# A four-layer graph network on one core: bias adds, norm steps and residual sums placed on other engines

**Profiler page.** One profiled execution on the slowest core, in us unless ns is written; L12 is line 12 of the kernel. 1 busy time (PEld: TensorE's weight loads), 2 busy tenths in 40 slices (PEclk: granted clock), 3 DMA queues, 4 the chain that ended last, 5 costly groups with the idle time before them and its releaser, 6 DMA issues. The chain is left out here.

```text
span 4996.6 us, 90737 instructions
## 1 busy us (share of the span) xinstructions
PE 4563.9 (91%) x21673; PEld 3506.0 (70%) x21722; DVE 3986.5 (80%) x13147; ACT 2805.1 (56%) x6326; POOL 2476.3 (50%) x2462
## 2 busy tenths in 40 slices
PE   4999998779999999999888888888799999699998
PEld 3666664448888888888767777777566666577777
DVE  4777778979999999999859999999855555567666
ACT  1787886545555555555547777777611111366565
POOL 3555551237777777777466666666365554000000
PEclk8999996569999999999979999999899999899999
DMA  6777778954444444444468888787555554677775
GB/s 138 210 225 222 223 223 257 298 187 135 150 152 153 149 148 152 153 153 148 143 184 252 244 244 244 243 243 243 183 172 163 163 164 146 193 228 228 223 228 160
DMA packets 911233, 970.10 MB, mean 194 GB/s; under 512 B 104899, under 2 KB 867258, under 8 KB 910892
## 3 DMA queue, kind: packets, MB, share of 16 engines
q1 hardware_dynamic: 500692, 471.58, 32.9%
q10 hardware_dynamic: 327416, 315.35, 18.6%
q0 software_dynamic: 82784, 179.41, 12.3%
HBM read 654.56 MB, written 363.57 MB: 204 GB/s over the span
## 5 line engine op out<-in xcount | busy, mean ns | idle before, releaser
L1186 POOL DMA_INDIRECT nodes_near_rows<-hh_d,source_row x392 | 394.9, 1007 | 401.3 <-DVE nodes_weighted L1403 292.6
L586 POOL DMA_INDIRECT layer_xg<-in_x,edge_rows x392 | 386.7, 987 | 358.5 <-PE layer_t_ps L627 241.5
L884 POOL DMA_INDIRECT nodes_near_rows<-x_d,nodes_cur x392 | 419.0, 1069 | 238.2 <-POOL nodes_cur L879 170.8
L1542 POOL DMA_INDIRECT edges_xg<-x_d,edge_rows x392 | 372.9, 951 | 264.3 <-PE edges_x_ps L1568 172.6
L485 ACT ACTIVATE nodes_x<-nodes_outer_rows,nodes_outer_shift,nodes_outer_rstd 128x256 f32<-128x256 f32 x784 | 428.0, 597 | 61.1 <-issue 51.4
L1597 ACT ACTIVATE edges_xT<-edges_x_ps 128x512 f32<-128x512 f32 x196 | 117.1, 597 | 524.7 <-PE edges_x_ps L1568 524.7
L1806 PE MATMUL nodes_agg<-w_s,nodes_xT 128*128 128x256 f32 x1568 | 405.5, 381 | 0.0
L1004 PE MATMUL nodes_h_ps<-w_h,nodes_x2T 128*128 128x272 f32 x1568 | 392.2, 393 | 8.1 <-ACT nodes_x2T L1081 8.1
L660 PE MATMUL layer_agg<-layer_msg,layer_hot 128*128 128x264 f32 x784 | 314.2, 540 | 73.5 <-issue 65.7
L642 PE MATMUL layer_kv_ps<-w_kv,layer_xT 128*128 128x512 f32 x784 | 372.3, 597 | 1.0 <-DVE layer_made L751 1.0
L994 PE MATMUL nodes_out_ps<-w_b,nodes_hid 128*128 128x256 f32 x1568 | 371.2, 380 | 1.4 <-DVE nodes_inner_rows L925 0.8
(11 more groups left out here) (223 smaller groups left out, 12341.3 us busy)
## 6 DMA issues: line engine op xcount, KB each, us to landing
nodes_xin<-x_d SPq DMA_DIRECT2D x588, 256.0 KB, 3.8
layer_msg<-msg_d SPq DMA_DIRECT2D x392, 132.0 KB
hh_d<-nodes_hh ACTq DMA_DIRECT2D x196, 264.0 KB, 4.1
nodes_msg<-msg_d SPq DMA_DIRECT2D x392, 132.0 KB, 3.1
x_d<-layer_y ACTq DMA_DIRECT2D x196, 256.0 KB, 3.8
x_d<-nodes_x2b ACTq DMA_DIRECT2D x196, 256.0 KB, 3.5
nodes_hin<-hh_d SPq DMA_DIRECT2D x196, 256.0 KB, 3.9
x_d<-nodes_x ACTq DMA_DIRECT2D x196, 256.0 KB
```

Source lines behind the costliest of these rows:

```text
L586: gp.indirect_dma_start(out=xg[:, c % 8, k, :], out_offset=None, in_=x, in_offset=bass.IndirectOffsetOnAxis(ap=edge_rows[:, c, k:k + 1], a ...
L884: gp.indirect_dma_start(out=near_rows[:, r, h, :], out_offset=None, in_=x1_d, in_offset=bass.IndirectOffsetOnAxis(ap=cur[:, r, h:h + 1], a ...
L1186: gp.indirect_dma_start(out=near_rows[:, u % NR, h, :], out_offset=None, in_=hh_d, in_offset=bass.IndirectOffsetOnAxis(ap=source_row[:, 2 ...
L1542: gp.indirect_dma_start(out=xg[:, c % 8, k, :], out_offset=None, in_=x3_d, in_offset=bass.IndirectOffsetOnAxis(ap=edge_rows[:, c, k:k + 1] ...
```

**Old kernel.**

| what | value |
|---|---|
| time, median of 3 | 5001.02 us (4994.6 to 5005.99) |
| profiled execution: its time, its span | 4998.33 us, 4996.6 us |
| TensorE busy | 4563.9 us, 91% |
| VectorE busy | 3986.5 us, 80% |
| ScalarE busy | 2805.1 us, 56% |
| GpSimd busy | 2476.3 us, 50% |
| mean granted TensorE clock | 0.938 |

**Reference program.**

```python
x = _layernorm(x + L0(x))   # q, k, v of x; exp(clip(k[src].q[dst])) weights, segment sums over dst
x = _layernorm(x + L1(x))   # segment sum of x[src], two dense layers, norm with gamma and beta, relu
x = _layernorm(x + L2(x))   # attention over the edges and one loop per node:
    # h = x @ W; e = leaky(a_src[src] + a_dst[dst]); alpha = softmax over dst
    # y = segment_sum(h[src] * alpha) + bias + x;  L2(x) = norm(y) * ln_w + ln_b
x = _layernorm(x + L3(x))   # e = edge_attr @ We; k_j = (x@Wk+bk)[src] + e; v_j = (x@Wv+bv)[src] + e
    # alpha = softmax over dst of (x@Wq+bq)[dst].k_j;  segment_sum(v_j * alpha) + x @ Ws + bs
```

**Change tried.** In the preparation, the loads and arithmetic for layer 2's attention weights and for the split bias move into layer 0, where VectorE does one piece in each of 12 steps, and layer 0 loads its edge windows at unit 8 and later. Only layer 2's bias is still added by TensorE; layer 3's four biases are added by VectorE. In layer 2's nodes the two norms of a step share one square root, one reciprocal and one shift, the product with ln_w goes to SBUF instead of PSUM, GpSimd instead of VectorE makes the residual sum there, the ring of gathered rows is 20 long, not 16, that of one-hots 20, not 18, that of x 8, not 9, and most lags are one longer. In layer 3's nodes GpSimd makes the one-hots and the norm's factors (by a power of -1/2), and the transpose of the shares stands at the end of TensorE's step.

```diff
     def layer0(...):
-        MASKS = U0 + 6
+        MASKS, WEIGHTS = U0 + 24, U0 + 56
...
+                    if WEIGHTS <= s < WEIGHTS + 12:
+                        weights(s - WEIGHTS)
...
     def nodes2(...):
-        NR, HR, XR, WR, HOT, LATER = 16, 5, 9, 4, 18, 12
+        NR, HR, XR, WR, HOT, LATER = 20, 5, 8, 4, 20, 12
...
+                    u = at(21)                                   # GpSimd
+                    if u is not None:
+                        scaled = outer_rows[:, u % 4, :, :]
+                        gp.wait_ge(scaled_done, u + 1)
+                        gp.tensor_tensor(scaled, scaled, xin[:, u % XR, :, :], ALU.add).then_inc(outer_filled, 1)
...
                         if u >= 4:
-                            pe.wait_ge(outer["filled"], u - 3)
+                            pe.wait_ge(scaled_done, u - 3)
...
+                    if at(20) is not None or at(23) is not None: # VectorE, both norms in one
+                        b, of = two_norms(s - 1, at(20), at(23))
+                        ve.wait_ge(rooted, s - 19)
+                        nc.vector.reciprocal(rstd[:, b, of, :], dev[:, b, of, :]).then_inc(inverted, 1)
...
-                        nc.vector.tensor_tensor(in_halves(agg[u % 4]), in_halves(agg[u % 4]), both(rows["L2_gnn_ln_w"]), ALU.mult)\
+                        nc.vector.tensor_tensor(outer_rows[:, u % 4, :, :], in_halves(agg[u % 4]), both(rows["L2_gnn_ln_w"]), ALU.mult)\
                             .then_inc(scaled_done, 1)
...
-                        nc.vector.tensor_tensor(outer["rows"][:, u % 4, :, :], in_halves(agg[u % 4]), xin[:, u % XR, :, :], ALU.add)\
-                            .then_inc(outer["filled"], 1)
...
     def edges3(...):
-                        nc.tensor.matmul(kv_ps[r][:, :], ones3[:, :], bias3[:, 2 * D:4 * D], start=True, stop=False)
...
+                        nc.vector.tensor_tensor(of_chunk[:, :], of_chunk[:, :], kv_bias[:, :], ALU.add).then_inc(kv_biased, 1)
...
     def nodes3(...):
+            @blk.gpsimd
+                    u = at(16)
+                        for h in range(2):
+                            last = gp.tensor_scalar(hot[:, u % 4, h, :], iota[:, :], target_rel[:, 2 * u + h:2 * u + h + 1], None, ALU.is_equal)
+                    u = at(20)
+                        link(gp.tensor_scalar(ln["spread"][:, b, :], ln["moments"][:, b, :, 1], LN_EPS, None, ALU.add))
+                        link(gp.tensor_tensor(ln["rstd"][:, b, :], ln["spread"][:, b, :], minus_half[:, :], ALU.pow))
+                        link(gp.tensor_tensor(ln["back"][:, b, :], ln["moments"][:, b, :, 0], ln["rstd"][:, b, :], ALU.mult))
+                        gp.tensor_scalar(ln["shift"][:, b, :], ln["back"][:, b, :], -1.0, None, ALU.mult).then_inc(ln["shifted"], 1)
...
+                        nc.vector.tensor_tensor(in_halves(agg[u % 4]), in_halves(agg[u % 4]), both(root_bias), ALU.add).then_inc(based, 1)
...
-                            nc.tensor.matmul(to, ones3[:, :], bias3[:, D:2 * D], start=False, stop=False)
```

More of the change, by code:

```diff
@@ L218, in marked, with row @@
         return mark, settle
+    def row(ap, n, parts=P):
+        return bass.AP(ap.tensor, ap.offset, [[0, parts], [1, n]])
     def prepare(sb, ps, sem, sems, block):
@@ L341, in _ @@
                 link(last)
[L342 to L347, removed]
+                ve.wait_ge(edges_in[1], 48)
+                nc.vector.tensor_copy(ends_f[:, 1, :, :], ends_c[:, 1, :, :]).then_inc(cast, 1)
+                nc.vector.tensor_copy(pairs[:, :, :, 1], ends_c[:, 1, :, :])
                 ve.wait_ge(turned, 1)
@@ L358, in _ @@
                                                    iota[:, 0:width].unsqueeze(1).to_broadcast([P, EC, width]), op)
+                    if mask is below_lo:
+                        ve.wait_ge(edges_in[0], 48)
+                        nc.vector.tensor_copy(ends_f[:, 0, :, :], ends_c[:, 0, :, :]).then_inc(cast, 1)
+                        nc.vector.tensor_copy(pairs[:, :, :, 0], ends_c[:, 0, :, :]).then_inc(paired, 1)
                 last.then_inc(masks, 1)
@@ L374, in _ @@
                 ve.wait_ge(weights_in, 16 * LOADS)
[L375 to L393, removed]
             @blk.tensor
@@ L519, in layer0 @@
     def layer0(sb, ps, sem, sems, block):
+        att = sb("att", [P, 2, D])
+        wprod = sb("wprod", [P, D])
+        watt = sb("watt", [P, KC, 2 * H])
+        b3 = sb("b3", [3, BV * D])
+        b3_part = sb("b3_part", [3, BV * D], BF16)
+        b3_sum = sb("b3_sum", [3, BV * D])
+        more_in = sem("more_in")
         pairs = sb("pairs", [P, GROUPS_OF_UNITS, 2 * P], I32)
@@ L596, in _ @@
                 sp.dma_start(windows.rearrange("(k t) w -> t k w", t=WB), wrow[:, :, :]).then_inc(lists_out, 16)
[L597 to L601, removed]
-                for u in range(UNITS):
+                for u in range(UNITS):
+                    if 8 <= u < 8 + H:
+                        h = u - 8
+                        sp.wait_ge(lists_out, 16)
+                        sp.dma_start(pairs[h * 2 * GU:(h + 1) * 2 * GU, 0:WHOLE, :],
+                                     windows[0:WHOLE * 2 * GU, :].rearrange("(g w) x -> w g x", w=2 * GU)).then_inc(pairs_in, 16)
+                        sp.dma_start(pairs[h * REST:(h + 1) * REST, WHOLE, :], windows[WHOLE * 2 * GU:TILES, :]).then_inc(pairs_in, 16)
                     if u < LATE:
@@ L666, in _ @@
             def _(act):
+                for k, name in enumerate(("L2_gnn_att_src", "L2_gnn_att_dst")):
+                    act.dma_start(att[:, k, :], row(a[name], D)).then_inc(more_in, 16)
+                for k, name in enumerate(split_biases):
+                    act.dma_start(b3[:, k * D:(k + 1) * D], row(a[name], D, 3)).then_inc(more_in, 16)
                 def body(s, at):
@@ L718, in _, with weights @@
                 link(nc.vector.memset(go_on[:, :, :], 0.0))
+                def weights(piece):
+                    if piece == 0:
+                        ve.wait_ge(more_in, (2 + BV) * 16)
+                        link(nc.vector.tensor_tensor(b3[:, 0:D], b3[:, 0:D], rows["L2_gnn_ln_b"][0:3, :], ALU.subtract))
+                        nc.vector.tensor_scalar(gin[:, :], gin[:, :], 1.0, None, ALU.add)
+                    elif piece <= 2 * KC:
+                        k, j = (piece - 1) // 2, (piece - 1) % 2
+                        link(nc.vector.tensor_tensor(wprod[:, :], w2_h[:, k, 0:D], att[:, j, :], ALU.mult))
+                        link(nc.vector.tensor_reduce(watt[:, k, j * H:(j + 1) * H],
+                                                     wprod[:, :].rearrange("p (h c) -> p h c", h=H), axis=AX.X, op=ALU.add))
+                    elif piece == 2 * KC + 1:
+                        nc.vector.tensor_copy(w2_h[:, :, D:D + 2 * H], watt[:, :, :])
+                    elif piece <= 3 * KC + 1:
+                        k = piece - 2 * KC - 2
+                        nc.vector.tensor_tensor(w3_s[:, k, k * P:(k + 1) * P], w3_s[:, k, k * P:(k + 1) * P], ident[:, :], ALU.add)
+                    elif piece <= 3 * KC + 4:
+                        k = piece - 3 * KC - 2
+                        link(nc.vector.tensor_copy(b3_part[:, :], b3[:, :]))
+                        link(nc.vector.tensor_tensor(b3[:, :], b3[:, :], b3_part[:, :], ALU.subtract))
+                        if k == 0:
+                            link(nc.vector.tensor_scalar(b3_sum[:, :], b3_part[:, :], ident[0:3, 0:1], None, ALU.mult))
+                        else:
+                            link(nc.vector.scalar_tensor_tensor(b3_sum[:, :], b3_part[:, :], ident[0:3, k:k + 1], b3_sum[:, :],
+                                                                ALU.mult, ALU.add))
+                    else:
+                        link(nc.vector.tensor_copy(bias3[0:3, :], b3_sum[:, :]))
                 def masks(of, g):
@@ L1154, in nodes2 @@
         x3 = sb("x3", [P, 4, 2, D])
[L1155 to L1159, removed]
+        inner_parts, outer_parts = sb("inner_parts", [P, 4, 2, 6]), sb("outer_parts", [P, 4, 2, 6])
+        outer_rows = sb("outer_rows", [P, 4, 2, D])
+        moments = sb("moments", [P, 4, 2, 2, 2])
+        dev, rstd, shift = (sb(name, [P, 4, 2, 2]) for name in ("dev", "rstd", "shift"))
+        filled, outer_filled, inner_measured, outer_measured = sem("filled"), sem("outer_filled"), sem("inner_measured"), sem("outer_measured")
+        inner_merged, outer_merged, rooted, inverted, shifted = (sem("inner_merged"), sem("outer_merged"), sem("rooted"), sem("inverted"),
+                                                                 sem("shifted"))
+        inner_normed, outer_normed = sem("inner_normed"), sem("outer_normed")
         agg = [ps(f"agg{k}") for k in range(4)]
@@ L1309, in body @@
                         nc.vector.memset(near_rows[:, s, :, :], 0.0).then_inc(zeroed, 1)
[L1310 to L1322, removed]
+                    tops, shares = (g // GU if g is not None and g % GU == 0 else None for g in (at(12), at(14)))
```

(108 more changed lines are left out.)

170 lines of the change are left out of this document (85 added, 85 removed).

**Outcome.** The kernel now needs 4.4% less time.

The changed kernel takes 4778.83 us (4775.27 to 4781.17, 4 runs) against 4999.89 us (4994.6 to 5005.99, 4 runs): a ratio of 0.9557, 95% interval 0.954 to 0.9573. Its profiled execution took 4778.9 us, the span is 4776.8 us, the mean granted TensorE clock 0.950 (0.938 before).

The account below looks back on a forecast made before the run. TensorE was taken to bound layer 3's edges and nodes, VectorE and TensorE together layer 2's nodes. Edges -42, layer 3's nodes -75, layer 2's nodes -70, start -12: about -200, giving 4802 us, range 4725 to 4890.

Parts of the forecast that it names:

- the start: Preparation: about 14 us of VectorE bias splitting and weight products move into layer 0's idle VectorE time; -12 us.
- layer 3's nodes: TensorE-bound at 3.54 us a unit; dropped bias matmuls and hidden transpose wait save 0.43 us a unit, -84, taken as -75.
- layer 3's edges: TensorE-bound at 3.23 us a chunk; dropping the 512-column bias matmul saves 0.21 us over 196 chunks, -42 us.
- layer 2's nodes: 5.38 us a unit, neither VectorE nor TensorE alone the limit; 5.0 expected, 0.35 us over 205 steps, about -70 us.
- the bias matmul: Layer 3's nodes: two bias matmuls of 256 columns leave TensorE, saving 0.21 us a unit.
- the wait of the shares' transpose: Layer 3's nodes: TensorE's only wait, 0.22 us a unit, hidden by moving the transpose to the end of the step.
- a reserve for the loads: Layer 3's nodes: -75 us taken instead of -84, since the loads' share rises.
- the one-hots on GpSimd: Layer 3's nodes: one-hots, with norm scalars, go to an idle GpSimd; no separate size given.
- VectorE, forecast at 2.7 us a chunk: Layer 3's edges: VectorE gains one 128x512 add, about 0.69 us, and stays near 2.7 of 3.0 us.
- VectorE's lighter load: Layer 2's nodes: VectorE loses the 0.66 us residual sum and about 0.35 us of paired small norm steps a unit.
- TensorE at 4.7 us a unit: Layer 2's nodes: TensorE needs about 4.7 us, so the period can't fall below that; GpSimd's work makes 4.6 us.
- The way to a slower kernel: Both node stages: in-order GpSimd becomes the limit at 5.9 and 4.3 us a unit; about 5200 us, slower 0.05.

**Why the prediction came close in time, and which of its steps were wrong.**

The forecast was 4802 us, and 4778.83 us was measured. The main cause of the outcome is that TensorE has fewer columns to stream and hardly pauses any more: each of layer 3's two stages won about 40 us from dropped bias matmuls, layer 3's nodes another 39 from a wait that is gone, and layer 2's nodes 40 to 45 from a clock that hardly ever halves behind a pause any more. Of the 219.5 us by which the last store came earlier, 90.2 came in layer 3's nodes, 64.9 in layer 2's nodes, 37.3 in layer 3's edges, 28.6 in the start and layer 0; layer 1's nodes took 1.5 more. The total lies 23 us from the forecast partly by luck: the terms of the start and of layer 3's nodes were too small by 17 and 15 us, those of layer 3's edges and of layer 2's nodes too large by 5 each, and the mechanism behind the last was another.

- Layer 3's nodes: 75 us were forecast, from 42 for the bias matmul and 42 for the wait of the shares' transpose, with a reserve for the loads. With one bias matmul per tile put back in that stage, and VectorE's bias add left out, it grew by 41.8 us; with the transpose put back at the head of the step it grew by 39.1. Both terms were right. The reserve was wrong: after the change TensorE is busy 125 of 125 us at a DMA share of 0.85, so the loads hold nothing up. Some 9 us of the 90.2 are explained by neither and were not tried. The forecast listed the one-hots on GpSimd among the helps; made by VectorE again they cost nothing (1.6 us less).
- Layer 3's edges: 42 us were forecast, 37.3 measured. A chunk takes 3.02 us instead of 3.23, which is the 0.21 us that the forecast gave to 512 columns. TensorE's first transpose starts 13.2 us after the last store of the stage before, not 10.3, and that 3 us of a later start is most of what is missing; the forecast left it out. VectorE, forecast at 2.7 us a chunk, was busy 2.4; it was not the limit either way.
- Layer 2's nodes: 70 us were forecast, 64.9 measured, but the step behind it was wrong, and that the sizes agree is luck. It read VectorE at 92% and TensorE at 88% as two loads near their limits and took the gain from VectorE's lighter load, 1.0 us a unit: 0.66 for the residual sum and 0.35 for paired small norm steps. VectorE's busy time fell by 0.46 us a unit, from 4.93 to 4.47, and by their rows the paired steps saved 0.06 us (0.74 to 0.68). The forecast did not see that TensorE's clock fell to half (1.2 GHz) for 6.8 or 3.4 us after a pause of 2.6 us once per group of 8 units. When the kernel before got nothing but five useless matmuls ahead of that pause, its stage fell from 1120.7 to 1075.4 us, and the kernel by 39.5 us by the medians: 40 to 45 of the 64.9 us are to be had from the clock alone. The other 20 to 25 are put down, by difference and not by a run, to the lighter VectorE, which was 94% busy once the clock was up. That the change removes the pause is shown by undoing its parts: with the residual sum on VectorE again the stage took 1151.9 us, with the norms' small steps as two instructions each 1147.9 us, and in both a pause of over 2 us and the clock of 0.50 came back. Neither part alone is enough. The other parts of the change in this stage (the product to SBUF, the longer lags, the longer ring of one-hots) were not undone. The Trainium skill, page "TensorE: Matmul & The Clock Gate", section "HAM oscillation — how this bites in real kernels", describes such a cycle, in which each burst of matmuls starts slow again because of the wait ahead of it; these traces agree in layer 2's nodes, with 0.50 after each pause of about 2 us or more there.
- The limit of the new layer 2 stage: the forecast said TensorE at 4.7 us a unit and an expected 5.0. Those 4.7 us held matmuls at the halved clock; at 1.00 TensorE was busy 4.55 us a unit. The period is 5.01 us in the steady part, but by the trace GpSimd sets it: two gathers of 1.0, two adds of 1.28, and pauses of 0.16 and 0.30 us between its own instructions, which the forecast's 4.6 us left out.
- The longer ring of gathered rows had no part that can be seen: with 17 slots instead of 20 layer 2's nodes took 1.4 us less.
- The start: 12 us were forecast, 28.6 measured, the worst-sized term. Up to layer 0's first gather 16.6 us were won. The bias and weight arithmetic that left the preparation was 14.6 us, of which, by difference, 11 came through. The forecast missed that the preparation now takes the destination list first and no longer stands 7.2 us waiting for the source list: its last cast starts at 34.3 us instead of 39.8, 5.5 us more. And it missed layer 0's own 12.0 us: with the windows' loads put back at the head of the queue 8.1 of them are lost. The remaining 4 are not explained.
- The way to a slower kernel, GpSimd as the limit of both stages at 5.9 and 4.3 us a unit, did not come. GpSimd's adds stayed at 1.28 us, and its layer 3 work fits in 3.05 us.

Open is why layer 2's nodes are slower in the new order with the sum on VectorE (1151.9 us), or with the small norm steps apart (1147.9 us), than in the kernel before (1120.7 us), which has both. The dips were longer: all 23 lasted 6.8 us with the sum on VectorE, where a third of the kernel before's lasted 3.4 us; half of that difference is some 14 of the 31 us. Filling the pause of the kernel with the sum on VectorE took away 40.3 us, but the 0.96 clock shows that some dips stayed.

**What to carry to other kernels.**

Read the granted clock of a stage in windows of a few us before the busy shares: a rare step that lets TensorE stand for 2 to 3 us can cost again behind itself, and then a few tenths of a us on other engines can be worth 90 us of a stage of 1056 us. Where such a pause can't be removed, a few matmuls into an unused part of a bank that TensorE owns just then can pay: they won 40 to 45 us of 1120.7 here. Add up an in-order engine's work with the pauses between its instructions, not only their lengths.

**What the runs showed of the hardware.**

- In the steady part of layer 2's nodes each pause of TensorE of 1.8 to 2.8 us was followed by a granted clock of 0.50 for 6.8 or 3.4 us. After pauses of 0.9 to 1.15 us it fell in some groups and not in others: in the kernel before with its pause filled, 1.15 us at 2978 us was followed by 3.4 us at 0.50, and 1.15 us at 3061 us was not. In layer 3's nodes of the kernel before, a pause of 1.87 us once per group left the clock at 1.00 (4375 to 4875 us). So the length of a pause alone did not decide.
- The same instructions ran layer 2's nodes in 1055.8 and in 1067.5 us, in the second case with dips of the clock until 2865 us instead of 2645.
- GpSimd's 128x512 add took 1277 ns beside a VectorE that was 89% busy, against 1278 ns before. The Trainium skill, page "GPSIMD Engine Reference", section "Key points", says that GpSimd contends with VectorE instructions that have two SBUF inputs; in this stage, where VectorE's 128x512 operations read PSUM with one of their inputs, no slowing is to be seen. In layer 1's nodes, where VectorE has instructions with two SBUF inputs, GpSimd's add of the same size took 1276 ns in the median, but up to 1581.
- On GpSimd a 128x128 one-hot took 609 ns (280 ns on VectorE), and a power over 128x2 elements 719 ns, where its other operations on as many took 201 to 235 ns.
